# Attention pooling in a recommendation kernel: softmax weights brought to the lanes by transfers, another lane order, pooling at the head of the next group

## The diff under test

- The weights are no longer spread by matmuls. Two transfers on the SP queue per group bring the unscaled exponentials to the lanes (`lane_w`, 50 per lane) and the inverse of their sum (`lane_inv`, one per lane); the mask-making operation on VectorE multiplies by both.
- ScalarE takes the exponential straight from the logits in PSUM, and VectorE takes the maximum from there; the logits copy and the scaling pass on ScalarE go.
- The lane order within a strip changes from (sequence, quarter, example) to (example, sequence, quarter), so that the lanes of one example are neighbours.
- The pooling moves from the end of one body to the head of the next, before that body's lookups; the hidden layers and the logits stand earlier among the lookups; on VectorE the one-hot waits are for every second lookup, and count, weights, maximum, inverse and masks change places.

```diff
...
 
         ident = sb("ident", [P, P])
-        SHIFT0 = COLS * (SQ - 1)
-        shift = sb("shift", [P, SHIFT0 + P])
         gather_lanes = sb("gather_lanes", [P, SEQS * GB])
         gather_cols = sb("gather_cols", [P, 2, SEQS * GB])
...
         hid = sb("hid", [D, HB, ROW])
         neg_max = sb("neg_max", [P, SEQS])
+        row_max = sb("row_max", [P, SEQS])
         exp_sum = sb("exp_sum", [P, SEQS])
-        inv_sum = sb("inv_sum", [P, SEQS])
+        inv_sum = sb("inv_sum", [P, SEQS, QUARTERS])
+        lane_inv = sb("lane_inv", [P, 1])
         prob = sb("prob", [P, SEQS, L])
+        lane_w = sb("lane_w", [P, LQ])
         lane_sel = sb("lane_sel", [P, LQ, SEQS * GB])
         restT = sb("restT", [P, P, REST])
...
                     sp.nop(nofuse=True)
                 sp.dma_start(cat_of[u][:, :], cat_turned[bass.ds(g, 1), :].to_broadcast([P, LQ * P])).then_inc(cat_spread[u], 16)
+
+            def spread_weights(n):
+
+                sp.wait_ge(exp_ready, SEQS * (n + 1))
+                sp.nop(nofuse=True)
+                if not (isinstance(n, int) and n == 0):
+                    sp.wait_ge(lane_sel_ready, n)
+                    sp.nop(nofuse=True)
+                sp.dma_start(lane_w[:, :], prob[0::SQ, :, :].rearrange("b s l -> b (s l)")).then_inc(lane_w_loaded, 16)
+                sp.wait_ge(inv_ready, n + 1)
+                sp.nop(nofuse=True)
+                sp.dma_start(lane_inv[:, :], inv_sum[0::SQ, :, :].rearrange("b s q -> b (s q)")).then_inc(lane_w_loaded, 16)
 
             load_idx(0, 0)
...
                 spread_cat(g, u)
 
-            for g in range(2):
-                feed(g, g)
-            with nc.Fori(1, GROUPS // 2 - 1, engines=[sp.engine], hint_back_edge=True) as t:
+            for g in range(PEEL):
+                feed(g, g % 2)
+                if g >= 2:
+                    spread_weights(g - 2)
+            with nc.Fori(PEEL // 2, GROUPS // 2 - 1, engines=[sp.engine], hint_back_edge=True) as t:
                 for u in range(2):
                     feed(2 * t + u, u)
+                    spread_weights(2 * t + u - 2)
             for g in range(GROUPS - 2, GROUPS):
                 feed(g, g % 2, more=False)
+                spread_weights(g - 2)
+            for g in range(GROUPS - 2, GROUPS):
+                spread_weights(g)
 
             sp.wait_ge(hid_put, 2 * COLS * GROUPS)
...
                 for r in range(STRIPS):
                     s = slice(r * D_CAT, (r + 1) * D_CAT)
-                    nc.tensor.matmul(columns(r, lo, end), w_cat[s, i, :], catT[v][s, i::COLS, lo:end],
+                    nc.tensor.matmul(columns(r, lo, end), w_cat[s, i, :], catT[v][s, i * SQ:(i + 1) * SQ, lo:end],
                                      start=True, stop=stop)
 
...
                 s = slice(h * D_ID, (h + 1) * D_ID)
                 return nc.tensor.matmul(columns(r, lo + h * n, lo + (h + 1) * n), w_id[s, COLS * r + i, :],
-                                        turned_ids[s, r * LANES + i:(r + 1) * LANES:COLS, :], start=False, stop=stop)
+                                        turned_ids[s, r * LANES + i * SQ:r * LANES + (i + 1) * SQ, :], start=False, stop=stop)
 
             def add_rest(v, i):
...
                     last.then_inc(logit_add, 1)
 
-                def spread_weights():
-
-                    if first:
-                        return
-                    pe.wait_ge(prob_ready, b + 1)
+                def pool_rows(n, w):
+
+                    pe.wait_ge(lane_sel_ready, n + 1)
                     pe.nop(nofuse=True)
-                    if last_one or final:
-                        pe.wait_ge(cat16_ready, GROUPS)
-                        pe.wait_ge(count_ready, GROUPS)
-                    else:
-                        pe.wait_ge(cat16_ready, g + 2)
-                        pe.nop(nofuse=True)
-                        pe.wait_ge(count_ready, g + 2)
-                        pe.nop(nofuse=True)
-                    if not second:
-                        pe.wait_ge(poolT_ready, b)
-                        pe.nop(nofuse=True)
-                        pe.wait_ge(lane_sel_ready, b)
-                        pe.nop(nofuse=True)
-                    for q in range(SQ):
-                        last = nc.tensor.matmul(sp_w, shift[:, SHIFT0 - COLS * q:SHIFT0 - COLS * q + P],
-                                                prob[:, q // QUARTERS, (q % QUARTERS) * LQ:(q % QUARTERS + 1) * LQ],
-                                                start=(q == 0), stop=(q == SQ - 1))
-                    last.then_inc(spread_put, 1)
-
-                def pool_rows():
-
-                    if first:
-                        return
-                    pe.wait_ge(lane_sel_ready, b + 1)
+                    pe.wait_ge(cat_moved, NBLK * (n + 1))
                     pe.nop(nofuse=True)
-                    pe.wait_ge(logit_ready, b + 1)
-                    pe.nop(nofuse=True)
-                    pe.wait_ge(cat_moved, NBLK * (b + 1))
-                    pe.nop(nofuse=True)
-                    if not second:
-                        pe.wait_ge(pooled_ready, b)
+                    if not (isinstance(n, int) and n == 0):
+                        pe.wait_ge(pooled_ready, n)
                         pe.nop(nofuse=True)
                     m = SEQS * GB
...
                     pe.reg_add(heads_taken, heads_taken, NF + NR)
 
-                lookups(0, 2)
+                if not first and not second:
+                    pool_rows(g - 2, u)
+                lookups(0, 4)
+                hidden(0)
+                lookups(4, 5)
                 if not first and not second:
                     gather_pooled(g - 2)
-                lookups(2, 5)
-                hidden(0)
-                lookups(5, 7)
+                lookups(5, 6)
                 if not last_one and not final:
                     turn_indices(g + 1)
-                lookups(7, 9)
+                lookups(6, 7)
                 hidden(1)
                 add_logits(0)
-                lookups(9, 13)
+                lookups(7, 10)
                 hidden(2)
                 add_logits(1)
-                lookups(13, 17)
+                lookups(10, 13)
                 hidden(3)
                 add_logits(2)
-                lookups(17, 20)
+                lookups(13, 16)
                 add_logits(3)
-                lookups(20, 28)
-                spread_weights()
-                lookups(28, NCH)
+                lookups(16, NCH)
                 turn_items()
-                pool_rows()
 
                 if last_one:
+                    pool_rows(b, v)
                     gather_pooled(b)
                     pe.wait_ge(user_gathered, 16 * CH)
...
                     if first:
                         return
-                    act.wait_ge(logit_add, COLS * (b + 1))
+                    act.wait_ge(max_ready, b + 1)
                     if not second:
-                        act.wait_ge(spread_put, b)
-                    act.activation(prob[:, :, :].rearrange("b s l -> b (s l)"), lp[:, 0:ROW], ACT.Identity,
-                                   bias=b2[:, :]).then_inc(logit_ready, 1)
-                    act.wait_ge(max_ready, b + 1)
+                        act.wait_ge(lane_w_loaded, 32 * b)
                     for s in range(SEQS):
-                        act.activation(prob[:, s, :], prob[:, s, :], ACT.Exp, bias=neg_max[:, s:s + 1],
+                        act.activation(prob[:, s, :], lp[:, s * L:(s + 1) * L], ACT.Exp, bias=neg_max[:, s:s + 1],
                                        accum_out=exp_sum[:, s:s + 1]).then_inc(exp_ready, 1)
-                    act.wait_ge(inv_ready, b + 1)
-                    for s in range(SEQS):
-                        last = act.activation(prob[:, s, :], prob[:, s, :], ACT.Copy, scale=inv_sum[:, s:s + 1])
-                    last.then_inc(prob_ready, 1)
-
-                def keep_sums():
-
-                    if first:
-                        return
-                    act.wait_ge(chunk_pooled, NC * (b + 1))
-                    if not second:
-                        act.wait_ge(pool_put, b)
+
+                def keep_sums(n):
+
+                    act.wait_ge(chunk_pooled, NC * (n + 1))
+                    if not (isinstance(n, int) and n == 0):
+                        act.wait_ge(pool_put, n)
                     act.activation(pooled[:, :], pool_sums, ACT.Copy).then_inc(pooled_ready, 1)
 
...
 
                 if not first and not second:
+                    keep_sums(g - 2)
+                keep_hidden(0)
+                if not first and not second:
                     keep_pooled(g - 2)
-                keep_hidden(0)
                 if not last_one and not final:
                     keep_cats(g + 1)
+                keep_hidden(1)
                 keep_block(0)
-                keep_hidden(1)
                 keep_hidden(2)
+                keep_hidden(3)
                 keep_block(1)
-                keep_hidden(3)
```

(103 more changed lines are left out.)

## The computation

```python
def _attention_pool(seq, tgt, w1, b1, w2, b2):
    t = jnp.broadcast_to(tgt[:, None, :], seq.shape)
    cat = jnp.concatenate([seq, t, seq - t, seq * t], axis=-1)
    h = jax.nn.relu(cat @ w1 + b1)
    logits = h @ w2 + b2
    w = jax.nn.softmax(logits, axis=1)
    return jnp.sum(w * seq, axis=1)
...
cand = jnp.concatenate([emb_item_id[cand_item_id], emb_item_cat[cand_item_cat]], axis=-1)
exp_seq = jnp.concatenate([emb_item_id[exp_item_id], emb_item_cat[exp_item_cat]], axis=-1)
ipv_seq = jnp.concatenate([emb_item_id[ipv_item_id], emb_item_cat[ipv_item_cat]], axis=-1)
exp_out = _attention_pool(exp_seq, cand, att_w1, att_b1, att_w2, att_b2)
ipv_out = _attention_pool(ipv_seq, cand, att_w1, att_b1, att_w2, att_b2)
x = jnp.concatenate([num_feat1[:, None], num_feat2[:, None], user, cand, exp_out, ipv_out], axis=1)
...
```

## Where the time went without the edit

| | |
|---|---|
| time, median of 3 runs | 4865.76 us (4848.16 to 4872.98) |
| profiled execution | 4875.24 us, span 4873.3 us, mean granted TensorE clock 0.983 |
| TensorE busy | 4570.6 us (94%) |
| VectorE busy | 4026.3 us (83%) |
| ScalarE busy | 2199.2 us (45%) |
| GpSimd busy | 2621.4 us (54%) |
| chain that ended last, by engine | PE 69%, issue 10%, DVE 8%, POOL 6%, ACT 3%, DMA 2% |
| DMA | 314.37 MB, mean 65 GB/s |

### Its profile

How to read it: one execution, slowest core, us unless ns; L and a number is a source line. 1 busy time by engine, 2 the same in 40 slices (tenths; PEclk the granted TensorE clock), 3 DMA queues, 4 the chain that set the end, 5 groups by cost and what they waited for, 6 DMA issues and landing times.

```text
span 4873.3 us, 233033 instructions
## 1 busy us (share of the span) xinstructions
PE 4570.6 (94%) x87194; PEld 3131.6 (64%) x87194; DVE 4026.3 (83%) x11706; ACT 2199.2 (45%) x4766; POOL 2621.4 (54%) x2593
## 2 busy tenths in 40 slices
PE   4999999999999999999999999999999999999997
PEld 2666666666666666666666666666666666666664
DVE  6888888888888888888888888888888888888881
ACT  1444444444444444444444444444444444444443
POOL 6555555555455545555555555555555555555552
PEclk9999999999999999999999999999999999999998
DMA  3223333323333333342232343332333333233321
GB/s 65 60 62 76 63 62 76 62 64 75 60 61 63 75 61 63 68 70 61 76 62 62 66 71 62 64 75 61 63 75 62 71 67 63 62 77 62 62 62 9
DMA packets 151009, 314.37 MB, mean 65 GB/s; under 512 B 92935, under 2 KB 93769, under 8 KB 133833
## 3 DMA queue, kind: packets, MB, share of 16 engines
q0 software_dynamic: 81152, 82.74, 19.3%
q1 hardware_dynamic: 69067, 218.86, 12.7%
HBM read 299.75 MB, written 1.65 MB: 62 GB/s over the span
## 4 chain that ended last, share of the span: by engine, by line
PE 69%; issue 10%; DVE 8%; POOL 6%; ACT 3%; DMA 2%; POOLq 1%; DVEq 1%; SPq 0%; ACTq 0%
PE cp L584 32%; PE hb L550 11%; PE hb L545 8%; PE lp L631 7%; POOL rows L388 6%; DVE onehot L1093 4%; PE lp L679 3%; PE misc L656 3%; PE hb L526 2%; DMA rows<-in_emb_item_id,idx 2%; ACT prob L862 1%; DVE sorted_keys L982 1%; DVE keys L987 1%; PE misc L692 1%; PE hb L772 1%
## 5 line engine op out<-in xcount | busy, mean ns | idle before, releaser
L388 POOL DMA_INDIRECT rows<-in_emb_item_id,idx x2488 | 2554.2, 1027 | 2141.1 <-PE lp L679 1400.3
L1093 DVE TENSOR_SCALAR onehot<-cat_of,table_row 128x1536 bf16<-128x1536 f16 (+1 forms) x4096 | 2501.2, 648 | 174.5 <-PE cp L584 173.9
L584 PE MATMUL cp<-onehot,cat_parts 128*32 128x384 bf16 x49152 | 2346.5, 336 | 147.0 <-DVE rows L1108 66.2
L584 PEld LDWEIGHTS cp<-onehot,cat_parts 128*32 128x32 bf16 x49152 | 1451.0, 97 | 916.6 <-issue 424.7
L839 ACT ACTIVATE hid<-hb,poolT 96x400 f32<-96x400 f32 x2048 | 1042.5, 586 | 1284.6 <-PE hb L550 1284.6
L550 PE MATMUL hb<-seq_area,w_id 64*96 64x96 f32 x8192 | 632.1, 269 | 4.5 <-issue 4.3
L550 PEld LDWEIGHTS hb<-seq_area,w_id 64*96 64x96 f32 x8192 | 480.7, 159 | 203.1 <-issue 136.8
L848 ACT ACTIVATE seq_area<-cp 128x384 f32<-128x384 f32 (+1 forms) x512 | 262.3, 512 | 664.5 <-PE cp L584 659.9
L1118 DVE SCALAR_TENSOR_TENSOR w_id<-prod_id,candT,wseq_id 128x96 f32<-128x96 f32 x2048 | 515.2, 309 | 0.0
L545 PE MATMUL hb<-seq_area,w_cat 32*96 32x208 f32 (+1 forms) x8192 | 482.0, 349 | 5.4 <-ACT hid L839 4.5
L631 PE MATMUL lp<-hid,w_cols 96*32 96x400 f32 x4096 | 449.6, 510 | 1.3 <-ACT hid L839 1.3
(11 more groups left out here) (118 smaller groups left out, 2103.0 us busy)
## 6 DMA issues: line engine op xcount, KB each, us to landing
cat_of<-cat_turned SPq DMA_DIRECT2D x128, 1600.0 KB
rows<-in_emb_item_id,idx POOLq DMA_INDIRECT x2488
idx_raw<-in_seq_item_id SPq DMA_DIRECT2D x128, 25.0 KB
idx_raw<-in_seq_item_cat SPq DMA_DIRECT2D x128, 25.0 KB
cat_turned<-cat SPq DMA_DIRECT2D x128, 12.5 KB
rows<-in_emb_item_id,idx_fixed POOLq DMA_INDIRECT x16, 3.4
rows<-in_emb_item_cat,idx_fixed POOLq DMA_INDIRECT x16, 2.8
rows<-in_emb_user,idx_fixed POOLq DMA_INDIRECT x16, 5.4
```

The source lines that it names most:

```text
L388: return pool.indirect_dma_start(out=dst, out_offset=None, in_=table, in_offset=bass.IndirectOffsetOnAxis(ap=at, axis=0))
L584: last = nc.tensor.matmul(cp[m % 2][s, 0:w * LANES], cat_parts[:, c, k, :], onehot[m % 2][:, c, 0:w * P].rearrange("p (l x) -> p l x", x=P ...
L1093: V.tensor_scalar(onehot[m % 2][:, c, 0:w * P], cat_of[u][:, a * P:(a + w) * P], table_row[:, c:c + 1], None, ALU.is_equal).then_inc(oneho ...
```

## Timing with the edit

The kernel now needs 2.2% more time.

The changed kernel took 4975.73 us (4971.77 to 4984.93, median of 4), the kernel before 4868.88 us in the same comparison: ratio 1.0221, 95% interval 1.0193 to 1.0248. It is 107 us slower, where 4640 us were forecast.

The account below looks back on a forecast made before the run. TensorE, busy 35.20 of 37.00 us, was taken to bound the group loop. Sum: 4866 - 245 (spread) + 40 (item waits) - 20 (category waits) = 4641 us; predicted 4640 us, between 4550 and 4740.

Parts of the forecast that it names:

- TensorE bounds the loop, so 245 us leave the sum.: Group loop: TensorE sets its time, so removing the spread's eight matmuls, 1.92 us per group, saves about 245 us.
- The gathers give back 40 us.: Item waits: the 21 groups already waiting for gathered items wait about 1.9 us longer each, 40 us in all.
- The masks should still be there: Before the pooling: VectorE's work between is about as long as both transfers, so masks should be ready when pooling begins.
- the rival that transfers queue behind the gathers and come late: Pooling: masks over 2 us late per group, 2.3 us times 128 replacing 1.92, about 4915 us; slower overall had chance 0.05.
- the sum had 20 for the first: TensorE's 66.2 us of waits for moved categories may shrink by 20 us: finer one-hot waits, earlier logits, later count.
- The lane order with the lanes of one example side by side: Hidden-layer inputs: closer quads change only strides, and were given no gain.

## Afterwards

### Why the prediction was wrong

The forecast was 4640 us, with 245 us less for the eight matmuls per group that left TensorE; measured were 4976 us against 4869 us before. Two things went wrong: what the matmuls' removal was worth, and what the new order cost.

**Main cause of the slowdown.** The new order put the last hidden layer in front of the 14th lookup of a group. VectorE, which may be 16 one-hots ahead, is held there, and then has 14.0 us of work in one piece up to the pooling masks, where TensorE has 11.5 us left. TensorE's wait for the masks went from 2.3 to 258.4 us, more than the 245 us that the spread had cost. Moving that hidden layer, and the two logits behind it, back by one lookup cut this wait to 74.6 us and the time to 4917 us; with the gathers held at 16 per group (the other items are not fetched), so that they limit nothing, the same move took the kernel from 4997 to 4724 us. With the old orders put back on TensorE, ScalarE and VectorE the kernel took 4882 us, so the new orders together cost some 95 us, and what is left of the change gained nothing as long as all items are gathered.

**"TensorE bounds the loop, so 245 us leave the sum."** This step failed first, and it would have failed with the old order too. The prediction took the matmuls' 1.92 us per group as time that leaves. The piece was on the chain of the kernel before, but a path almost as long ran beside it. Chain of the kernel before, from the spread to the pooling (start, us, what), and VectorE's masks in its timeline:

```profile
2449.53 2.22 PE cp L584 x48
2451.75 1.46 PE hb L526 x12
...
2453.32 2.34 PE lp L679 x100
```

```profile
2451.04 1.81 DVE L1137 TENSOR_TENSOR lane_sel<-misc,gather_lanes 128x1600 f32<-128x1600 f32 x1
```

The masks were done at 2452.85, 0.47 us before the pooling started, so no more than that could come out here. From the end of the last logits to the start of the pooling passed 9.93 us (median over the loop) in the kernel before, with all gathers and with 16; with the spread left out, the old orders put back and 16 gathers it was 9.87 us, and TensorE waited 265 us for the masks in place of spreading weights. TensorE's busy 35.2 of 37 us was true, and still not the measure: VectorE's maximum, eight one-hots, sort steps and mask operation between logits and pooling set that stretch.

**"The gathers give back 40 us."** That the gathers give some back was right; the size was not, because the prediction counted only the 21 groups that already waited for their items. In the changed kernel, where the masks held the loop back anyway, the wait for items grew by 62 us (54.2 to 116.1). With the old orders put back, where groups with few gathers ran faster, 80 groups waited, 304.9 us in all (251 us more), and that kernel took 4882 us, no faster than before. Times from one pooling to the next, averaged over the groups with as many gathers between the two (the first five and the last two groups left out):

| gathers (groups) | before | old orders back, no spread | changed |
|---|---|---|---|
| 18 (45) | 36.45 us | 35.18 us | 37.15 us |
| 20 (63) | 36.46 us | 37.03 us | 37.42 us |
| 22 (11) | 39.75 us | 41.07 us | 40.15 us |

Groups of 18 had room and became faster; groups of 20 and 22 did not. GpSimd's busy share of 54% hid this: the gathers start only when the pooling frees rows, and in the kernel before the items of a 20-gather group were ready 33.6 us after the pooling had begun, with the next transposes at 34.9 us (means). With 16 gathers in every group the kernel with the old orders took 4660 us. That this is near the forecast is luck: the kernel before takes 4787 us at 16 gathers, and the 127 us between them went with waits for one-hots and categories that fell from 123 to 12 us, while the spread's work was replaced by the wait for the masks.

**The clock** was missing from the sum. The mean granted clock fell from 0.983 to 0.968. At two levels, 1.2 and 2.4 GHz, this is 2 x 0.017 x 4873 = 166 us at the lower level before and 2 x 0.032 x 4977 = 319 us after; half of the difference, 76 us, is the most work that this can have lost, since time in which TensorE waited counts too. The Trainium skill, "TensorE: Matmul & The Clock Gate", Terms, gives the same account: the time at the lower clock times the share of pulses that are gated off. The trace agrees: the pooling matmuls alone took 74 us longer.

**"The masks should still be there", and the rival that transfers queue behind the gathers and come late.** The masks came late, about as much as the rival said (258 us over 106 groups, 2.4 us each), but not for its reason. Without any transfers the kernel still took 4959 us and waited 222.9 us. A `lane_w` transfer in the chain landed 1.81 us after its issue began.

**What else the sum missed.** The waits for categories and one-hots shrank by 101 us (66.2 to 7.6 and 45.6 to 3.4); the sum had 20 for the first and nothing for the second. Against it stood 89.7 us that no term had: the pooled sums were put one lookup behind the first hidden layer, and the next category transposes waited 0.7 us in each group for ScalarE to take them. The lane order with the lanes of one example side by side changed nothing, as forecast: the hidden-layer matmuls (item part; L550 before, L565 after) took 269 and 268 ns.

Still open: why the gathers were slower (1102 in place of 1018 ns each) with only TensorE's order put back, and again (1095 ns) with the last hidden layer moved by one lookup. In that last kernel the 464 gathers that ran beside VectorE's sort steps or their preparation took 1.52 us on average, all others 1.00; in the changed kernel these were 1.08 and 1.01 us. No run tests a cause. Open too is which of VectorE's moved calls made the kernel with all old orders back 116 us faster than the one with TensorE's and ScalarE's alone.

### What to carry to other kernels

- Before pricing a piece of the chain as a gain, ask for each wait behind it when its other producers were done. Here the masks were done 0.47 us and the items 1.3 us (20 gathers) before they were needed, so 1.92 us could not come out, though TensorE was 95% busy in the loop and GpSimd 54%.
- An engine that runs ahead through a fixed number of buffers is held by whatever its consumer does in front of the buffer that it needs next. Moving other work forward among the consumer's steps moves that hold; check what the producer still has to deliver behind it.
- On TensorE a wait can be paid twice, in the wait and in slower matmuls after it: here 2.63 us of wait and then 1.5 us of slower pooling. Not every wait is: one of 3.04 us was followed by a pooling at full clock.

### What the runs showed of the hardware

Waits of 2.4 us on average, in 106 of 128 groups, went with the lower clock in many of the poolings behind them: by the trace's clock records 57 poolings of the changed kernel ran for more than half of their time at 1.2 GHz, 8 of the kernel before. After 2.63 us idle a pooling took 3.85 in place of 2.34 us. Where nearly every group waited (16 gathers, new order) the lower clock held in 100 poolings and the mean granted clock was 0.956; where the wait was cut by one lookup's move (still 16 gathers), in 4, and the mean was 0.993. The Trainium skill, "Perfetto Trace Analysis", Matmul Optimizations, advises to run matmuls back to back in batches, because the engine scales its power by how much it is used; these two runs agree.

In one round of the kernel with the old orders back, the last gather of a group landed 5.76 us after its issue began, over three times as long as the small transfer of the weights (1.81 us), and GpSimd's step that reports the landing took another 1.69 us. Both lie on the round that the busy shares don't show.
